# One product of the LSTM cell update moved from VectorE to GpSimd

### What is the reference?

```python
def step(carry, x_t):
    h, c = carry
    g = x_t @ Wih.T + h @ Whh.T + bias
    i, f, gg, o = jnp.split(g, 4, axis=-1)
    c = sigmoid(f) * c + sigmoid(i) * tanh(gg)
    h = sigmoid(o) * tanh(c)
    return (h, c), None

h = relu(einsum('ts,bsh->bth', adj, x @ Wg0 + bg0))
h = relu(einsum('ts,bsh->bth', adj, h @ Wg1 + bg1))
for p in range(1, 5):
    wins = h[:, :nw * p, :].reshape(B * nw, p, H)      # nw = T // p
    last = lstm_last(Wih[p-1], Whh[p-1], bih[p-1], bhh[p-1], wins)   # p steps
    h = h.at[:, p-1::p, :].set(last)                   # the last position of each window
x = layernorm(x + h)
x = layernorm(x + graph_layer(x))
```

### What does the change do?

For steps s > 0 the product i*g is issued by GpSimd, which waits for the gates g and i. VectorE waits for the gate f, makes f*c, and then waits for both products before it adds them. Two semaphores of their own, forgotten (f*c) and chosen (i*g), take the place of two counts of dve_order. Steps s = 0 are as before.

```diff
 def adds(stage):
     if stage[0] == "L":
         n = len(gate_list(stage))
-        return {"gates": n, "acts": n, "c_ready": 1, "dve_order": 2 if stage[2] else 0}
+        return {"gates": n, "acts": n, "c_ready": 1, "forgotten": 1 if stage[2] else 0,
+                "chosen": 1 if stage[2] else 0}
     return ADDS[stage[0]]
@@ GpSimd
                                             in1=minus_half[:, some],
                                             op=ALU.pow).then_inc(S["rstd_ready"], 1)
+                elif stage[0] == "L" and stage[2] > 0:
+                    unit, w = lstm_index(seg, k) % 2, windows(stage)
+                    cand, i_gate = (gate[unit][g][:, 0:w] for g in (GG, GI))
+
+                    pool.wait_ge(S["acts"], value(seg, n, "acts", k) - 2)
+                    nc.gpsimd.tensor_tensor(out=cand, in0=i_gate, in1=cand, op=ALU.mult).then_inc(S["chosen"], 1)
@@ VectorE
-                    dve.wait_ge(S["acts"], acts - len(gate_list(stage)) + 2)
                     if stage[2] == 0:
+                        dve.wait_ge(S["acts"], acts - len(gate_list(stage)) + 2)
                         nc.vector.tensor_tensor(out=c, in0=i_gate, in1=cand, op=ALU.mult).then_inc(S["c_ready"], 1)
                     else:
-                        nc.vector.tensor_tensor(out=cand, in0=i_gate, in1=cand,
-                                                op=ALU.mult).then_inc(S["dve_order"], 1)
-
                         dve.wait_ge(S["acts"], acts - 1)
-                        nc.vector.tensor_tensor(out=c, in0=f_gate, in1=c, op=ALU.mult).then_inc(S["dve_order"], 1)
-
-                        dve.wait_ge(S["dve_order"], value(seg, n, "dve_order", k))
+                        nc.vector.tensor_tensor(out=c, in0=f_gate, in1=c, op=ALU.mult).then_inc(S["forgotten"], 1)
+
+                        dve.wait_ge(S["forgotten"], value(seg, n, "forgotten", k))
+                        dve.wait_ge(S["chosen"], value(seg, n, "chosen", k))
                         nc.vector.tensor_tensor(out=c, in0=c, in1=cand, op=ALU.add).then_inc(S["c_ready"], 1)
```

### Where does the old version spend its time?

One profiled execution on the slowest core, in us unless ns is written; L12 is line 12 of the kernel. 1 busy time (PEld: TensorE's weight loads), 2 busy tenths in 40 slices (PEclk: granted clock), 3 DMA queues, 4 the chain that ended last, 5 costly groups with the idle time before them and its releaser, 6 DMA issues.

```text
span 816.1 us, 15758 instructions
## 1 busy us (share of the span) xinstructions
PE 760.7 (93%) x5280; PEld 592.2 (73%) x5280; DVE 643.7 (79%) x1507; ACT 558.9 (68%) x1153; POOL 54.5 (7%) x32
## 2 busy tenths in 40 slices
PE   8998999998999979999799997999999999699956
PEld 6655975797568965789657896478975798368856
DVE  3687798875988768887688776897798878877786
ACT  1865677657686576856768576775787659694744
POOL 0000001010010101001010010100101000100122
PEclk9999999999999999999999999999999999999969
DMA  7200020001200012000120001200020001100011
GB/s 223 103 1 1 2 104 1 1 2 53 104 0 0 0 52 103 0 0 0 52 103 0 0 0 53 103 0 0 0 104 1 1 2 53 53 0 2 1 52 52
DMA packets 7256, 28.23 MB, mean 35 GB/s; under 512 B 1057, under 2 KB 1953, under 8 KB 5281
## 3 DMA queue, kind: packets, MB, share of 16 engines
q1 hardware_dynamic: 7200, 27.61, 9.4%
HBM read 19.22 MB, written 8.39 MB: 34 GB/s over the span
## 4 chain that ended last, share of the span: by engine, by line
PE 57%; DVE 23%; ACT 10%; issue 8%; DMA 1%; POOL 1%; DVEq 0%; SPq 0%; POOLq 0%; ACTq 0%
PE ps L902 10%; PE ps L928 6%; PE ps L929 6%; PE ps L930 6%; ACT gate L549 5%; PE ps L940 4%; PE ps L942 4%; PE ps L941 4%; DVE h_new L780 4%; PE ps L867 3%; PE ps L858 3%; PE ps L890 3%; PE ps L892 3%; PE ps L891 3%; DVE cell L759 3%
## 5 line engine op out<-in xcount | busy, mean ns | idle before, releaser
L549 ACT ACTIVATE gate<-ps,gate_bias 128x256 f32<-128x256 f32 (+2 forms) x624 | 304.3, 562 | 61.5 <-PE ps L942 29.9
L557 ACT ACTIVATE tanh_c<-cell 128x256 f32<-128x256 f32 (+2 forms) x176 | 90.1, 512 | 127.3 <-DVE cell L759 66.6
L928 PE MATMUL ps<-h_hi,wih_hi 128*128 128x256 f16 (+2 forms) x528 | 163.7, 310 | 12.1 <-DVE h_lo L789 10.2
L929 PE MATMUL ps<-h_lo,wih_hi 128*128 128x256 f16 (+2 forms) x528 | 162.9, 309 | 0.0
L930 PE MATMUL ps<-h_hi,wih_lo 128*128 128x256 f16 (+2 forms) x528 | 162.8, 308 | 0.0
L780 DVE TENSOR_TENSOR h_new<-gate,tanh_c 128x256 f32<-128x256 f32 (+2 forms) x176 | 95.3, 542 | 62.3 <-ACT tanh_c L557 61.7
L940 PE MATMUL ps<-prev_hi,whh_hi 128*128 128x256 f16 (+2 forms) x384 | 115.9, 302 | 5.7 <-DVE prev_lo L789 5.7
L941 PE MATMUL ps<-prev_lo,whh_hi 128*128 128x256 f16 (+2 forms) x384 | 115.8, 301 | 0.0
L942 PE MATMUL ps<-prev_hi,whh_lo 128*128 128x256 f16 (+2 forms) x384 | 115.8, 301 | 0.0
L502 POOL TENSOR_TENSOR rstd<-var,minus_half 128x16 f32<-128x16 f32 (+1 forms) x22 | 53.0, 2409 | 755.8 <-DVE var L630 755.8
L902 PE MATMUL ps<-wl_sb,zk 128*128 128x128 f32 x768 | 89.5, 275 | 0.0
(11 more groups left out here) (83 smaller groups left out, 1260.3 us busy)
## 6 DMA issues: line engine op xcount, KB each, us to landing
xg<-x SPq DMA_DIRECT2D x16, 512.0 KB, 4.7
xr<-x SPq DMA_DIRECT2D x8, 1024.0 KB, 6.6
out<-v SPq DMA_DIRECT2D x7, 1024.0 KB, 4.8
wih_sb<-w_ih SPq DMA_DIRECT2D x4, 256.0 KB, 5.8
whh_sb<-w_hh SPq DMA_DIRECT2D x3, 256.0 KB, 7.1
out<-v SPq DMA_DIRECT2D x1, 512.0 KB, 2.6
out<-v SPq DMA_DIRECT2D x2, 256.0 KB, 2.0
wl_sb<-w_l SPq DMA_DIRECT2D x1, 192.0 KB, 5.7
```

The lines of the kernel that those rows point to most:

```text
L549: nc.scalar.activation(gate[unit][g][:, 0:w], ps[:, seg.banks[k][j], 0:w], ACT.Tanh if g == GG else ACT.Sigmoid, bias=gate_bias[:, p - 1, ...
L557: nc.scalar.activation(tanh_c[unit][:, 0:w], cell[unit][:, 0:w], ACT.Tanh).then_inc(S["tanhc"], 1)
L928: nc.tensor.matmul(o, w_hi[:, g, :], x_hi, start=True, stop=False)
L929: nc.tensor.matmul(o, w_hi[:, g, :], x_lo, start=False, stop=False)
```

### How long did it take before?

| what | value |
|---|---|
| median of 3 runs | 819.06 us (818.5 to 819.32) |
| the profiled execution: time, span | 817.86 us, 816.1 us |
| PE busy | 760.7 us (93%) |
| PEld busy | 592.2 us (73%) |
| DVE busy | 643.7 us (79%), 1507 instructions |
| ACT busy | 558.9 us (68%) |
| POOL busy | 54.5 us (7%), 32 instructions |
| granted TensorE clock, mean | 0.977 |
| chain that ended last, by engine | PE 57%, DVE 23%, ACT 10%, issue 8% |

### Did it help?

New time over old: 1.0541, so slower.

The kernel after the change takes 863.53 us (median of 4, 859.78 to 865.33), the kernel before 818.78 us on the same chip: 1.0541 times as long, 95% interval 1.0504 to 1.0578, or 44.8 us more. The forecast was slower, 830 us with a range of 820 to 839; the loss is four times the forecast one.

A forecast was written before the change was run, and what follows sets the result against it. The prediction took TensorE to bound most of each turn. From 819 us, it added 13 for the stalls and 1 for delays elsewhere and took off 3 as the likely gain: 830 us, 8 times in 10 between 820 and 839.

The forecast's parts named there:

- the place and the mechanism: At level 4, step 1, stream 1, GpSimd's product waits behind the rstd power, so h is late and TensorE stalls 1.9 us.
- 0.89 us of it is slack: At the recurrent matmuls, h had been ready at 481.55 for a start at 482.44, so 0.89 us of delay is absorbed.
- TensorE stalls 2.78 - 0.89 = 1.9 us: At the recurrent matmuls after the queued product: the add starts 2.78 us later, less 0.89 us of slack.
- 13 us in all: The 1.9 us TensorE stall, taken once in each of the seven turns that have this stage: 7 x 1.9.
- Elsewhere a product longer than VectorE's adds small delays to the chain, which I put at 1 us: At the products away from the power, GpSimd's longer time delays the chain a little, 1 us in the sum.
- about 3 us as likely: Likely gain from shorter TensorE waits on h with the products off VectorE; at most 15.9 us if every wait shrank.
- about twice as slow: Two-input elementwise work on GpSimd against VectorE, from the skill: product 0.84 us, stall 2.3 us, 16 us in all.

### Why the prediction had the sign and not the size

**The main cause.** GpSimd makes the second norm's power, about 3 us, right ahead of the product of level 4, step 1, stream 1, and works in order; the add of that cell update, and with it h, comes 3 us late, and TensorE, which bounds the kernel, stands for 2.84 to 3.14 us in each of seven turns. With the product issued ahead of the power and all 96 products still on GpSimd, the kernel took 835.7 instead of 863.5 us: 27.8 of the 44.8 us hang on that order. That product alone on GpSimd, behind the power, took the kernel from 818.8 to 839.4 us.

**Right: the place and the mechanism.** The prediction said that the product of level 4, step 1, stream 1 has to wait behind the power in GpSimd's queue, that the add is late by that wait, that 0.89 us of it is slack, and that this comes in seven turns. With the kernel before, and its one add made to wait for the power, TensorE's stall was 1.48 us; the same reckoning, 2.40 us of delay less the slack, gives 1.5.

**Failed: "TensorE stalls 2.78 - 0.89 = 1.9 us", and 13 us in all.** The term was too small in three ways.
- The product was put at VectorE's 0.42 us as a bound; on GpSimd it takes 0.72 us, and the add starts 0.11 us behind its end. So the add came 3.02 us later behind the power's start than before, not 2.78. With this product alone on GpSimd the stall was 2.02 us.
- Behind it, the next product starts at 504.43 together with VectorE's prev_lo, the low part of h, at 504.44, which then takes 0.99 us instead of 0.42. That is 0.56 of the 0.82 us by which the stall of 2.84 us exceeds 2.02; for the rest TensorE comes to the matmul 0.26 us sooner behind the power's start. The sum had no term for what a product on GpSimd does to VectorE's instructions.
- A stall was taken to cost its own length. Behind the 2.84 us, in five of the seven turns, the granted clock fell; in the turn from 441.67 to 547.41 us it was 0.75 and 0.68 in the next two stretches of 3 us, where it had been 1.00, and 32 graph matmuls went from 3.74 to 5.07 us. With 24 matmuls of no use put into the stall the clock behind it stayed at 1.00 and the kernel took 854.3 us, 9.2 us less. At the start of the following turn the half clock also lasted through a second 3 us stretch (0.54 for 1.00). The first turn, with the same stall but no fall of the clock behind it, is 4.01 us longer than before; the turn from 441.67 us is 6.71 us longer.

**Failed: "Elsewhere a product longer than VectorE's adds small delays to the chain, which I put at 1 us".** With the power out of the way 17 us stay (835.7 against 818.8). GpSimd's products lengthen VectorE's instructions: its busy time should have fallen by 47.3 us and rose by 13, so 60 us came back. Products that nobody waits for, put beside the kernel before, cost 31.7 us. The Trainium skill, "SBUF — State Buffer", section "SBUF: two separate sides", has GpSimd and a VectorE operation with two SBUF inputs take turns at one pair of ports, the one that starts first for its whole instruction; for the products the trace agrees: prev_lo, with two such inputs, starts 0.01 us after the product beside it and ends 0.28 us after it, at 505.43. For the power it does not: f*c, with two such inputs as well, started at 499.25, inside the power's 499.06 to 501.96, and took its usual 0.43 us.

**Failed: "about 3 us as likely" to win.** Nothing was won: the time freed on VectorE was taken back by the stretched instructions, and TensorE's wait for h at the input part stayed at 10.7 us (10.2 before).

**Right beside the sum: about twice as slow.** From the Trainium skill, "GPSIMD Engine Reference", section 3.1, which has a two-input operation about twice as slow on GpSimd, the prediction worked out 0.84 us for the 256-column product, an estimate. GpSimd took 726, 913 and 1391 ns for 256, 336 and 512 columns, VectorE 421, 504 and 685: 1.7, 1.8 and 2.0 times.

**Open.** The 17 us that stay are divided only in part. They are no wait for the slower product: with the product ahead of the power VectorE stood for none. One turn has the full clock both in that run (first line) and before. Columns: stretch, its length, busy time of PE, PEld, DVE, ACT and POOL, granted clock, DMA share, GB/s.

```profile
536.56:631.99 95.43, 93.07 (x660) 72.57 (x659) 80.39 (x169) 68.86 (x144) 17.11 (x14) 1.00 0.06 22
```

```profile
521.23:614.91 93.68, 92.73 (x660) 72.79 (x659) 78.69 (x181) 69.07 (x144) 6.41 (x2) 1.00 0.06 23
```

It is 1.75 us longer. The four turns before it, where the half clock at the start lasts longer (mean 0.97 for 0.98), are 2.5 to 3.3 us longer. Seven times 1.75 is 12 us, an estimate of what does not hang on the clock, the stretched VectorE instructions above all; the other 5 us would be the clock. No run took one of them away alone. The parts also don't add: 20.6 us for the one queued product and 17 us for all with the order mended make 37.6, not 44.8. One piece of the rest is visible: prev_lo's extra half microsecond needs both the queued product and its neighbour.

### What carries over to other kernels?

Before an operation moves to an idle engine, look at what that engine's queue holds right ahead of it: 3 us of in-order work that hurt nobody became a wait of the bounding engine, and swapping two instructions gave 27.8 us back. Charge the move with what it does to the old engine as well: here more time came back as longer VectorE instructions (60 us) than had been taken away (47 us). And price a TensorE stall by the work behind it, not by its length alone, since the clock behind the stall may fall.

### What did the runs show that had not been expected?

- More work made the kernel faster: 168 extra matmuls in the seven stalls took 9.2 us off the changed kernel.
- The length of a stall did not settle what the clock did behind it. After the change it fell to half behind five of the seven stalls of 2.84 to 3.14 us, and stayed at 1.00 behind two, of 2.85 and 2.88 us. With the one queued product it stayed behind six stalls of 2.02 to 2.21 us and fell behind one of 1.96 us.
- The half clock at the start of a turn, after a stand of about 4 us in both kernels, lasted for two stretches of 3 us in a turn after the change (0.50, then 0.54) and for one in the same turn before (0.52, then 1.00).
